# Seven of eight token transposes moved from TensorE to DMA in a fused attention and feed-forward kernel

### Which function is being tuned?

```python
h = relu(quant_linear(layernorm(x), w1, b1))     # 512 -> 2048
x = x + quant_linear(h, w2, b2)                  # 2048 -> 512
# quant_linear: the input to whole numbers 0..255 by one scale for the whole
# tensor, weights to -128..127 by one scale per output row, then einsum
```

### Which lines change?

The tokens of batches 1 to 7 are rounded into one of two buffers (`TOK`, in what held the weights' rounded rows) and turned from there by a DMA transpose into the place from which the products read them. The sync engine issues the seven transposes between the spills. The order of a turned batch is (tile, feature block, token) instead of (feature block, token), so a product reads its 512 columns as four runs of 128. Transposes on TensorE and copies out of PSUM stay for batch 0 alone, and the loop over batches takes two per turn.

```diff
-        TOK = xq_store[:, :].bitcast(BF16).rearrange("p (b q d) -> p b q d", b=B, q=Q)
+        XQT = xq_store[:, :].bitcast(BF16).rearrange("p (b q k i) -> p b q k i", b=B, q=Q, k=K)
+        TOK = [wqb[:, 4 * n:4 * n + 4, :] for n in range(2)]
+        tokens_flipped = [sem(f"tokens_flipped{n}") for n in range(2)]
@@ sync engine
+            def flip(b):
+                sp.wait_ge(tokens_rounded, 2 + b)
+                sp.dma_start_transpose(XQT[:, b, :, :, :].rearrange("p q k i -> p (q k) i"),
+                                       TOK[b % 2].rearrange("p q d -> p (q d)")).then_inc(tokens_flipped[b % 2], 16)
+
+            flip(1)
             for n in range(4):
                 for g in range(4):
+                    if 4 * n + g in (1, 3, 4, 6, 8, 10):
+                        flip({1: 2, 3: 3, 4: 4, 6: 5, 8: 6, 10: 7}[4 * n + g])
                     sp.wait_ge(hidden_ready, n * NF + 4 * g + 4)
                     sp.dma_start(h_dram[n, :, g * 2048:g * 2048 + 2048],
@@ VectorE
             def tokens_down(b):
                 dve.wait_ge(tokens_scaled, b)
-                v.tensor_scalar(TOK[:, b, :, :], X[:, b, :, :], MAGIC, 0.0, ALU.subtract, ALU.max).then_inc(tokens_rounded, 1)
-
-            def tokens_out(b):
-                dve.wait_ge(tokens_turned, 2 * b + 2)
-                for h in range(2):
-                    v.tensor_copy(XQ[:, b, :, 256 * h:256 * h + 256],
-                                  bank[6 + h][:, :].bitcast(BF16).rearrange("p (k s) -> p k s", k=K)).then_inc(tokens_copied, 1)
+                if b >= 3:
+                    dve.wait_ge(tokens_flipped[b % 2], 16 * ((b - 1) // 2))
+                if b == 2:
+                    dve.wait_ge(tokens_turned, 2)
+                v.tensor_scalar(TOK[b % 2], X[:, b, :, :], MAGIC, 0.0, ALU.subtract, ALU.max).then_inc(tokens_rounded, 1)
@@
-                if b + 1 < B:
-                    tokens_out(b + 1)
@@ TensorE
-                    if next_tokens is not None and f in (5, 8):
-                        if f == 5:
-                            pe.wait_ge(tokens_rounded, b + 3)
-                        turn_tokens(next_tokens, 0 if f == 5 else 1)
...
+            def flipped(b):
+                return lambda k: XQF[:, bass.ds(b * K * S, K * S)].rearrange("p (q k i) -> p q k i", q=Q, k=K)[:, :, k, :]
+
+            pe.wait_ge(tokens_copied, 2)
+            first_layer(0, lambda k: XQ[:, 0, k, :])
+            with pe.Fori(1, B - 1, 2) as b:
+                pe.wait_ge(tokens_flipped[1], b * 8 + 8)
+                first_layer(b, flipped(b))
+                pe.wait_ge(tokens_flipped[0], b * 8 + 8)
+                first_layer(b + 1, flipped(b + 1))
+            pe.wait_ge(tokens_flipped[1], 8 * B)
+            first_layer(B - 1, lambda k: XQT[:, B - 1, :, k, :])
```

More of the change, by code:

```diff
@@ L1250, in _, with first_layer @@
             pe.wait_ge(means_out, 1)
-            def first_layer(b, tokens, next_tokens):
-                pe.wait_ge(tokens_copied, 2 * b + 2)
+            def first_layer(b, tokens):
                 for f in range(NF):
```

### What does the profiler show before the change?

One profiled execution on the slowest core, in us unless ns is written; L12 is line 12 of the kernel. 1 busy time (PEld: TensorE's weight loads), 2 busy tenths in 40 slices (PEclk: granted clock), 3 DMA queues, 4 the chain that ended last, 5 costly groups with the idle time before them and its releaser, 6 DMA issues.

```text
span 486.1 us, 6710 instructions
## 1 busy us (share of the span) xinstructions
PE 384.7 (79%) x2041; PEld 200.8 (41%) x2065; DVE 404.4 (83%) x1322; ACT 307.0 (63%) x469; POOL 107.5 (22%) x102
## 2 busy tenths in 40 slices
PE   1988966953303444799789999999999989999996
PEld 1888852211101221433344444444444434444442
DVE  5899988999969998588759987667675899979983
ACT  2666775689801354567658888888878999733000
POOL 2034340000000000130079000000000295327950
PEclk9999995555555555599999999999999999999999
DMA  8994652000190000047737677200018928996624
GB/s 268 336 375 112 193 121 38 1 1 1 36 363 1 1 1 0 2 183 321 274 131 301 261 291 291 108 1 0 1 41 325 387 112 299 392 417 193 253 99 159
DMA packets 26756, 81.34 MB, mean 167 GB/s; under 512 B 8587, under 2 KB 8920, under 8 KB 19861
## 3 DMA queue, kind: packets, MB, share of 16 engines
q1 hardware_dynamic: 26728, 81.02, 45.4%
HBM read 45.25 MB, written 35.13 MB: 165 GB/s over the span
## 4 chain that ended last, share of the span: by engine, by line
PE 54%; DVE 20%; ACT 13%; DMA 6%; issue 4%; SPq 1%; POOL 1%; DVEq 0%; POOLq 0%; ACTq 0%
PE bank L1261 22%; PE bank L1322 16%; DVE big L886 4%; PE bank L1145 4%; ACT big L655 4%; PE bank L1202 3%; DMA big<-in_x 3%; DMA xq_store<-in_L_ffn_w 3%; DVE w1q_store L720 2%; DVE stats L746 2%; ACT xq_store L566 2%; DVE part L859 2%; DVE xq_store L1040 2%; PE bank L1242 2%; ACT w1q_store L587 1%
## 5 line engine op out<-in xcount | busy, mean ns | idle before, releaser
L1261 PE MATMUL bank<-xq_store,w1q_store 128*128 (+1 forms) x502 | 111.4, 379 | 1.5 <-DVE xq_store L993 0.9
L646 ACT ACTIVATE big<-bank,aff 128x512 f32<-128x512 f32 x128 | 99.1, 778 | 20.5 <-PE bank L1261 8.8
L1322 PE MATMUL bank<-w2q_store,xq_store 128*128 128x512 bf16 x438 | 96.9, 379 | 2.5 <-DVE xq_store L1040 1.8
L1010 DVE TENSOR_REDUCE hmax<-big 128x1 f32<-128x2048 f32 x30 | 68.0, 2281 | 11.8 <-ACT big L646 11.7
L655 ACT ACTIVATE big<-big,magic,qsc 128x2048 f32<-128x2048 f32 (+2 forms) x38 | 65.6, 1811 | 14.0 <-DMA big<-h_dram 10.5
L1261 PEld LDWEIGHTS bank<-xq_store,w1q_store 128*128 128x128 bf16 x512 | 49.5, 98 | 57.9 <-issue 1.1
L1322 PEld LDWEIGHTS bank<-w2q_store,xq_store 128*128 128x128 bf16 x448 | 43.6, 98 | 55.4 <-DVE xq_store L1040 3.4
L1040 DVE TENSOR_SCALAR xq_store<-big 128x2048 bf16<-128x2048 f32 (+2 forms) x38 | 48.1, 1305 | 5.4 <-ACT big L655 5.4
L1170 PE MATMUL bank<-way,walk 128*128 128x1 bf16 x91 | 17.0, 186 | 41.6 <-DVE big L886 41.5
L478 POOL TENSOR_TENSOR ctx_rows<-ctx_rows 128x512 f32<-128x512 f32 x12 | 20.5, 1739 | 131.7 <-DVE ctx_rows L1062 117.6
L1158 PE MATMUL bank<-identb,ybuf 128*128 128x128 bf16 x128 | 24.4, 294 | 20.9 <-ACT ybuf L574 19.0
(11 more groups left out here) (176 smaller groups left out, 640.0 us busy)
## 6 DMA issues: line engine op xcount, KB each, us to landing
h_dram<-big SPq DMA_DIRECT2D x16, 1024.0 KB, 3.8
big<-h_dram SPq DMA_DIRECT2D x16, 1024.0 KB, 7.8
x_dram<-big SPq DMA_DIRECT2D x8, 1024.0 KB, 3.9
big<-in_x SPq DMA_DIRECT2D x7, 1024.0 KB, 15.1
w1q_store<-x_dram SPq DMA_DIRECT2D x5, 1024.0 KB, 6.4
xq_store<-in_L_ffn_w SPq DMA_DIRECT2D x2, 2048.0 KB, 15.4
xq_store<-in_L_ffn_w SPq DMA_DIRECT2D x1, 4096.0 KB, 13.3
out<-w1q_store SPq DMA_DIRECT2D x4, 1024.0 KB, 8.2
```

Source lines behind the costliest of these rows:

```text
L646: a.activation(H[n % 4][:, f, :], bank[f % 6][:, :], ACT.Relu, bias=aff[:, 1, f:f + 1], scale=aff[:, 0, f:f + 1]).then_inc(hidden_ready, 1)
L1010: v.tensor_reduce(hmax[:, n * 4 + g:n * 4 + g + 1], H[n % 4][:, 4 * g:4 * g + 4, :].rearrange("p f s -> p (f s)"), AX, ALU.max).then_inc(h ...
L1261: last = t.matmul(bank[f % 6][:, :], W1[:, k, f * P:f * P + P], tokens(k), start=(k == 0), stop=(k == K - 1))
L1322: last = t.matmul(bank[4 * odd + q][:, :], HQ[:, odd, f, q * P:q * P + P], W2[:, f, :], start=(f == 0), stop=(f == NF - 1))
```

### How fast was the old version?

| what | value |
|---|---|
| median of 3 runs | 490.35 us (488.49 to 492.12) |
| profiled execution: time, span | 487.89 us, 486.1 us |
| PE busy | 384.7 us (79%) |
| DVE busy | 404.4 us (83%) |
| ACT busy | 307.0 us (63%) |
| first layer's products (line 1261), first start to last start | 243.4 to 361.3 us |
| chain that ended last: line 1261, line 1242 | 22%, 2% of the span |

### What was predicted before the run?

The prediction took TensorE to bound the first layer: 6.0 us saved in batches 1 to 6 and 2.3 us in batch 0, together about 8.2 us, with the transfers landing in time, giving 482.5 us, range 480 to 530.

### Faster or slower?

Change in run time: -1.4%.

The changed kernel takes 482.83 us (median of 4 runs, 482.33 to 484.26) against 489.42 us for the kernel before: a ratio of 0.9862, 95% interval 0.9813 to 0.9912. The profiled executions took 482.85 us (span 481.1) and 487.89 us (span 486.1).

What follows compares the result with a forecast made beforehand.

Steps and rivals of the forecast that it cites:

- a gain of about 8.2 us: First layer: 6.0 us from batches 1 to 6 plus batch 0's 2.3 us, together about 8.2 us, all on the path.
- TensorE paces the layer: First layer: TensorE sets the pace, 14.71 us per batch; ScalarE follows each bank and pauses 0.53 us at eight transposes.
- A batch's turning costs 1.0 us: First layer, batches 1 to 6: 64 products at 0.214 us take 13.7 us, so dropping turning saves 6.0 us in all.
- Batch 0 gives 2.3 us: Batch 0: TensorE stops for rounding until 249.92; without turning, batch 1 starts at 257.1 instead of 259.5, 2.3 us earlier.
- The transfers are free if each takes at most 3.7 us: Spill queue: seven transfers land in time at up to 3.7 us each, almost three times a plain copy.
- The tightest chain: Fifth transfer must land before batch 7 is rounded, before ScalarE's fourth batch near 285.5, with six spills ahead.
- The way to slower: Spill queue: small pieces make each transfer some 15 us, the seventh lands about 381, kernel about 524 us; slower: chance 0.37.

### Why the prediction came out right, and where its sum was off

The main cause: in the first layer TensorE is the bound, and the change takes the sixteen transposes per batch off it, while the transfers that replace them all land before anyone on the path needs them. With the changed kernel's clock held at full by idle products ahead of it, the first layer took 115.01 us, and as long with no turning at all. With the transposes put back on TensorE beside the transfers, on constant data that nothing reads, it took 121.26 us: 6.25 us more, 0.89 us for each of seven batches. The rest of the way to the 122.64 us of the kernel before, 1.38 us, is TensorE's stop in batch 0, where it waited for batch 1 to be rounded (ScalarE's pause there was 1.91 us, and 0.53 us without the stop). At equal clock the change is worth 7.6 us. As it stands the layer took 116.70 us, 5.94 us less than before, as its first 3.4 us ran at half clock; the median fell by 6.6 us, from 489.42 to 482.83.

That the forecast of 482.5 us lies 0.3 us from the measured 482.83 is in part luck. It took a gain of about 8.2 us off 490.35 us, the median of three executions; a fourth brought that to 489.42, and 23 later executions of the kernel before have a median of 488.59. So the starting time was 0.9 to 1.8 us too high and the gain 1.6 to 2.4 us too large, and the two nearly cancelled. Of the 2.26 us by which the layer's gain fell short, 1.69 are the clock and 0.6 the price of a batch's turning.

Point by point:

- **TensorE paces the layer, and what leaves it between the products comes back in full.** Right for batches 1 to 6. ScalarE's two pauses of 0.53 us per batch are gone, and it takes a bank every 0.863 us without a break.
- **A batch's turning costs 1.0 us, six batches 6.0 us.** This term was mis-sized. The forecast took a product at 0.214 us, from a run of 52 with a guess at its tail. ScalarE's steady 0.863 us for four products makes it 0.216, a batch 13.81 us, and the turning 14.71 - 13.81 = 0.90 us; six batches are 5.4 us. The trace before had this too: ScalarE's 13 banks in 11.14 us, the last of them 0.78 us long, are 0.863 us apart.
- **Batch 0 gives 2.3 us, as TensorE no longer stops for the rounding.** Right when the clock is at full: 0.89 + 1.38 = 2.27 us. But the step that failed is the clock: in the changed kernel as it stands only 0.6 us of the 2.27 arrives. The granted clock was at half in the first 3.4 us of the layer, which took 1.69 us: with TensorE's pauses before the layer filled with idle products the clock stayed at full and the layer shrank from 116.70 to 115.01 us. The forecast took the clock of the trace before for granted and put no price on a fall. The fall was not caused by a longer pause: TensorE's pauses just ahead (1.09 us, then 0.94 us) are the same in the two kernels, with nothing but sixteen transposes in the 3.3 us between the last idle product and the layer's first product, and the one before kept its clock there. Why the clock fell in one and not in the other was not settled.
- **VectorE's copies were not on the path.** The forecast put nothing on them, and nothing came: with TensorE's transposes put back and the copies still gone, a batch took 14.71 us again, as in the kernel before.
- **The transfers are free if each takes at most 3.7 us; what one takes, no row showed.** It held, with little to spare. One holds all 16 DMA engines for 3.3 to 3.8 us (by the busy share of the queue with and without the transfers), against 2.6 us for a spill of twice the size. The tightest chain was the one named: batch 7 is rounded into the buffer that the fifth transfer empties, and ScalarE's fourth batch overwrites the place of the unrounded tokens. The fifth transfer landed at about 284.5 us (the forecast wanted 284.3), VectorE waited 0.66 us for it, and batch 7 was rounded at 285.8. By the forecast's way of adding, from the first issue at 250.9 and with 15.6 us for six spills, that is 3.6 us for each of five transfers. ScalarE's fourth batch, put at 285.5 in the forecast, starts by its pace at 357.5 - 0.78 - 79 x 0.863 = 288.5, as the half clock had made it late. With the clock held that start is at 286.7, and batch 7 is rounded at 285.7: 1.0 us to spare.
- **The way to slower, 15 us per transfer.** It did not come about: the first, into an idle queue, landed in 4.4 us and the slowest, behind spills, in 10.4. A page of the Trainium skill, "VectorE: DVE Perf Modes", section "The three transpose paths", gives 1309 ns for a 128x128 transpose by DMA. Sixteen one after another would be 21 us, an estimate; the trace's 4.4 us to landing says that sixteen don't cost that one after another. Another page of the Trainium skill, "DMA: Bandwidth & Descriptors", section "Latency and other measured facts", gives 261 GB/s for DMA transposes with a non-contiguous middle dimension and about 350 to 400 GB/s for contiguous ones, so 1.3 to 2.0 us by estimate. The runs here show less: 512 KB in 3.3 to 3.8 us of the engines, 159 to 138 GB/s, beside spills in the same queue.

### What carries over to other kernels?

Here the work that stood between the instructions of the bounding engine cost its full time there, and nothing on the DMA engines, which had been busy for 0.70 of a batch. Price such work by the pace of the engine that follows (here 0.863 us per bank), not by the length of a merged run. A transfer that replaces it is to be priced twice, by the engines that it fills and by the buffer that its landing frees: here the DMA engines were about full from 253 to 313 us, and the chain that mattered ran through the reuse of a rounding buffer, not through the product that reads the result. After a change that moves nothing ahead of a stage, look at the granted clock at the stage's start all the same: 1.7 of 7.6 us was lost there and came back with eleven idle products.

### What did the runs show of the hardware?

- A DMA transpose from SBUF to SBUF of 128 x 2048 bfloat16 values moves as 2,080 packets of some 250 bytes, and occupies the 16 engines for 3.3 to 3.8 us, by difference of the queue's busy time, where half a 1 MB spill takes 1.3.
- It holds the issuing queue as well: 2.0 to 3.1 us when the queue is empty (three profiles) and, in the changed kernel, up to 7.3 us behind spills, where a plain spill in the kernel before held it 0.32 us. The spills among the transposes landed in 6.6 us (median) in place of 3.8, at no cost here.
- A product that reads its 512 columns as four runs of 128 goes at the same pace, 0.216 us, as one that reads them in one run.
- After the same two pauses of TensorE, 1.09 and 0.94 us with sixteen transposes between them, its granted clock was 0.50 (1.2 GHz) in the changed kernel's profile, and 1.00 (2.4 GHz) in the profiles of the kernel before, of the one with no turning and of the one with the idle transposes.
